# A three-layer graph network on one core: the dense part of layer one split and multiplied one part later

## The diff under test

VectorE splits the unit that is loaded into buffer g in part g + 1, not in part g. TensorE multiplies it three parts after g, not two: the unit of buffer 0 in part 3 of the same turn, and those of buffers 1 and 2 in parts 0 and 1 of the next turn; part 2 has no unit. The degree work keeps its parts, and the loads keep their condition.

```diff
@@ TensorE @@
             def tail(g, turn):
 
-                lag = PARTS // 2
-                of, at = (turn, g - lag) if g >= lag else (turn - 1, g + lag)
+                lag = PARTS - 1
+                of, at = (turn, g - lag) if g >= lag else (turn - 1, g + PARTS - lag)
                 unit = None if isinstance(of, int) and of < 0 else first_unit_at(of, at)
                 if unit is not None:
                     if isinstance(unit, int) and unit == 0:
@@ VectorE @@
             def tail(g, turn):
-                unit = first_unit_at(turn, g)
+                unit = first_unit_at(turn, g - 1) if g > 0 else None
                 if unit is not None:
-                    split_unit(0, g, unit, turn)
+                    split_unit(0, g - 1, unit, turn)
                 if g % 2 == 0 and not (isinstance(turn, int) and turn >= UNIT_TURNS):
                     window_degrees(turn * 2 + g // 2, g // 2)
```

## The program it belongs to

```python
def _sage_conv(x, src, dst, Wl, bl, Wr):
    agg = jax.ops.segment_sum(x[src], dst, num_segments=x.shape[0])
    deg = jax.ops.segment_sum(jnp.ones_like(dst, dtype=x.dtype), dst, num_segments=x.shape[0])
    mean = agg / jnp.maximum(deg, 1.0)[:, None]
    return mean @ Wl + bl + x @ Wr
...
h = jnp.maximum(_layernorm(x, axis=-1), 0.0)
...
h = _sage_conv(h, src, dst, Wl0, bl0, Wr0)
h = jax.nn.relu(_batchnorm(h, g0, b0))
h = _sage_conv(h, src, dst, Wl1, bl1, Wr1)
h = jax.nn.relu(_batchnorm(h, g1, b1))
return x + _sage_conv(h, src, dst, Wl2, bl2, Wr2)
```

## Where the time went without the edit

| | |
|---|---|
| median of 3 runs | 3752.6 us |
| profiled execution | 3760.55 us |
| its span in the trace | 3758.4 us |
| TensorE matmul busy | 3269.8 us (87%) |
| VectorE busy | 1877.9 us (50%) |
| GpSimd busy | 2584.8 us (69%) |
| one gather of 128 rows on GpSimd (L836), 2416 of them | 985 ns mean |
| one product of a dense unit (L1129, planes in area), 5018 of them | 372 ns mean |

### Profiler output for the unedited kernel

How to read it: one execution, slowest core, us unless ns; L and a number is a source line. 1 busy time by engine, 2 the same in 40 slices (tenths; PEclk the granted TensorE clock), 3 DMA queues, 4 the chain that set the end, 5 groups by cost and what they waited for, 6 DMA issues and landing times. The chain is left out here.

```text
span 3758.4 us, 65937 instructions
## 1 busy us (share of the span) xinstructions
PE 3269.8 (87%) x19058; PEld 2182.3 (58%) x19058; DVE 1877.9 (50%) x5255; ACT 718.2 (19%) x1438; POOL 2584.8 (69%) x2650
## 2 busy tenths in 40 slices
PE   3367777776999979899999999999897999999996
PEld 3256553333555557666676666666686655555553
DVE  7678667776788745333333333333282333333333
ACT  1225558883000015200000000000004000000003
POOL 5677776665777740377777777777653777777777
PEclk8577557887999989899898999999798999999995
DMA  5524456667777761866666666666549988889764
GB/s 138 154 86 173 170 193 255 252 264 240 202 199 200 204 212 54 274 186 186 181 189 181 180 183 185 188 181 183 197 127 294 270 234 240 231 236 242 214 182 163
DMA packets 769400, 744.22 MB, mean 198 GB/s; under 512 B 56551, under 2 KB 688249, under 8 KB 763754
## 3 DMA queue, kind: packets, MB, share of 16 engines
q1 hardware_dynamic: 671448, 521.86, 46.2%
q0 software_dynamic: 92832, 219.11, 20.5%
q10 hardware_dynamic: 4978, 1.59, 0.2%
HBM read 568.91 MB, written 173.44 MB: 198 GB/s over the span
## 5 line engine op out<-in xcount | busy, mean ns | idle before, releaser
L836 POOL DMA_INDIRECT ring<-table,idx_now x2416 | 2378.9, 985 | 846.0 <-issue 718.1
L1492 DVE TENSOR_TENSOR big<-big,ps 128x32 f32 (+1 forms) x2416 | 483.8, 200 | 1551.2 <-PE ps L1085 1089.4
L1129 PE MATMUL ps<-area 128*128 128x512 f16 (+2 forms) x5018 | 1075.2, 372 | 1.2 <-ACT big L1011 1.2
L1085 PE MATMUL ps<-onehot,ring 128*128 128x32 f32 x6592 | 880.8, 290 | 193.8 <-DMA ring<-table,idx_now 92.9
L1085 PEld LDWEIGHTS ps<-onehot,ring 128*128 128x128 f32 x6592 | 867.0, 211 | 250.4 <-issue 193.7
L1129 PEld LDWEIGHTS ps<-area 128*128 128x128 bf16 x5018 | 522.2, 108 | 485.2 <-issue 109.2
L947 ACT ACTIVATE idx_now<-idx_all 128x5 int32 (+3 forms) x516 | 106.1, 207 | 2522.8 <-PE ps L1085 2489.4
L1101 PE MATMUL ps<-area 128*128 128x392 f16 (+2 forms) x1808 | 373.8, 364 | 129.2 <-ACT big L961 78.8
L961 ACT ACTIVATE big<-ps 128x784 f16<-128x784 f32 x544 | 419.6, 821 | 131.6 <-PE ps L1101 126.9
L1591 DVE TENSOR_TENSOR area<-ps,area 128x1024 f16<-128x1024 f16 x454 | 392.5, 920 | 40.3 <-PE ps L1101 38.2
L1101 PEld LDWEIGHTS ps<-area 128*128 128x128 f16 x1808 | 174.3, 131 | 304.3 <-ACT big L961 178.5
(11 more groups left out here) (156 smaller groups left out, 1885.1 us busy)
## 6 DMA issues: line engine op xcount, KB each, us to landing
edge_count<-big SPq DMA_DIRECT2D x34, 3136.0 KB, 10.3
area<-edge_count SPq DMA_DIRECT2D x98, 1088.0 KB, 6.7
area<-edge_count SPq DMA_DIRECT2D x98, 640.0 KB
big<-edge_count SPq DMA_DIRECT2D x32, 1280.0 KB
ring<-table,idx_now POOLq DMA_INDIRECT x2416
area<-table SPq DMA_DIRECT2D x98, 256.0 KB
ring<-input SPq DMA_DIRECT2D x98, 256.0 KB, 2.6
input<-ring SPq DMA_DIRECT2D x48, 512.0 KB, 3.8
```

Of the source, the lines that this page charges most:

```text
L836: pool.indirect_dma_start(out=ring[:, g * n + j, 0:width], out_offset=None, in_=table[layer][:, :], in_offset=bass.IndirectOffsetOnAxis(ap ...
L1085: last = nc.tensor.matmul(to[:, m * W:(m + 1) * W], ring[:, k, m * P:(m + 1) * P], onehot[:, k, :], start=True, stop=True)
L1129: last = nc.tensor.matmul(dense_ps(layer, f, b_)[:, 0:wide].rearrange("p (h c) -> p h c", c=PAIR), plane[:, of:of + P], counts[:, at // PA ...
L1492: V.tensor_tensor(sums, sums, step, ALU.add).then_inc(s_acc[layer], 1)
```

## Timing with the edit

About level: a run takes 0.2% less time than it did.

The kernel takes 3747.04 us, the median of 20 runs (3741.29 to 3755.91); the kernel before takes 3754.95 us over the 20 runs beside them (3743.41 to 3766.25). The ratio is 0.998, with a 95% interval of 0.9972 to 0.9988: about 7.5 us of 3755, between 4.5 and 10.5 us.

A forecast was written before the change was run, and what follows sets the result against it. GpSimd's row gathers were taken to set the end of the layer. Its 13.4 us wait in the first dense turn would go, 2.5 us be given back, leaving 11 us gained: 3742 us, between 3735 and 3751.

The forecast's parts named there:

- The idle time turned into a lead: First dense turn: VectorE does part 0's degree work in its 14.9 us idle time; GpSimd's 13.4 us index-set wait goes.
- The term given back: 2.5 us lost again: VectorE's stop for the load in part 1, units landing in succession, gathers stretched by degree work.
- the lead is then kept: After the first dense turn, the remaining 11 us gain stays with the gathers, which keep the lead.
- VectorE still stops for the load: First dense turn: VectorE still waits for the load, now in part 1; counted within the 2.5 us given back.
- the units land one after another: First dense turn: the next units' rows arrive one after another; counted within the 2.5 us given back.
- the later turns bring nothing: Later dense turns: load, split and products all move one part, distances stay, so reordering should gain nothing.
- the split one part later is enough for the whole wait to go: First dense turn: splitting one part later readies part 2's index set before GpSimd's earlier gathers end; all 13.4 us go.
- The way to the slow side: TensorE delays part 2's index set some 2 us in 16 turns: about 20 us lost, 3773 us; slower's chance 0.08.

## Review

### Why the prediction was right, and which term it sized wrongly

In a dense turn VectorE splits the rows of a loaded unit and TensorE multiplies them; the degree work, VectorE's one-hots for the degree count, runs beside that. GpSimd gathers rows by index sets, and each set can be replaced when TensorE has made the sums of a part. The prediction said 3742 us, faster by 11, because VectorE stood idle in front of the first split while the degree work and additions of part 0 lay behind it, and GpSimd at last ran out of index sets. That is the main cause. Before, VectorE waited 14.9 us for the first unit's rows and GpSimd 13.4 us for the index set of part 2. After, they wait 2.2 us and not at all. With the splits moved in the first of the 17 turns alone the kernel was 6.0 us faster (ratio 0.9984, 0.9973 to 0.9995). With everything else of the change, but the splits of the first turn in their old parts, the wait was back at 13.1 us and the time could not be told from that of before (0.9996, 0.9986 to 1.0006).

Point by point:

- The idle time turned into a lead: right. GpSimd began to gather by the index set of part 2 15.7 us after the first row load's issue before, and 3.7 us after. Of the 13.1 us beyond the usual 0.3, 12.0 are gained. The missing 1.1 us is about what two gathers beside the degree work cost, which took 1.36 and 1.50 us where 0.94 is usual.
- The term given back was mis-sized. The prediction took 2.5 us for all of it. In the traces 12.0 us of lead end as 9.6 us at the end of the layer's dense part, but by larger terms that nearly cancel. GpSimd now waits 4.1 and 2.1 us for the sets that parts 0 and 2 of the second turn set free, where it had three small waits: beyond the usual 0.3 us each, 5.6 against 2.4, so 3.2 us lost. It waits 3.1 us more in the later turns. And its gathers take 4.1 us less (355.6 against 359.7). 12.0 - 3.2 - 3.1 + 4.1 = 9.8.
- That the lead is then kept: it was not. The prediction had no term for the stage behind the dense part, and there 3.6 us more are lost: from the first row load to the last copy of that stage the gain is 580.8 - 574.8 = 6.0 us. So 7.1 of the 13.1 us are given back, not 2.5. TensorE's products come a part later, so the last unit's do too, and SyncE issues the next stage's 6 MB load only then; the store of the reciprocal degrees behind it, for which their load back must wait, holds up SyncE for 3.4 us, not 1.6. In the traces of the three kernels with late products it is 3.4 to 3.8 us, in the five others 1.6 to 1.8. That the load is what slows the store is argued from this order; no run moved the load by itself. The timed gain, 7.5 us with an interval of 4.5 to 10.5, holds 6.0 and 9.6 but not the 11 of the forecast; the median of 3747.0 us is inside the range because the range was wide enough for a term almost three times its size.
- That VectorE still stops for the load, and that the units land one after another: right in kind. VectorE waits 3.6 us for the second unit's rows, the degree work of part 2 begins behind that, then the additions of part 2, and these are the last that TensorE waits for before the sums of part 0 that free the next index set. But it waits 0.7 us in all there: the first unit's 30 products, 9.00 us long where later ones take 6.64, stand before the same sums and end at 907.4 us. So most of the 4.1 us wait would be there without this stop.
- That the later turns bring nothing: right. With the later turns' order alone the dense part was 4.0 us shorter in its trace, through shorter gathers, but to the last copy of the next stage it took 582.3 us, against 580.8 and 582.3 in two traces of the kernel before. A higher granted clock of TensorE does not order the times either: over the dense part it was 0.92 before and 0.95 after, but 0.94 with the late products alone, which is the slowest kernel, and 0.93 with the first turn's splits alone.
- That the split one part later is enough for the whole wait to go: not by itself. With the splits of the first turn alone, the first unit's products stood before the sums of part 3 and waited 5.7 us for the unit's counts; GpSimd then waited 9.0 us for the set of part 3. With the products one part later too, the sums come first, and the longest wait is 4.1 us. Yet what the later products save there they cost behind the dense part: with VectorE's half of the change alone the kernel took 3747.7 us (ratio 0.9987, 0.9973 to 1.0), and its gain at the last copy of the next stage was 6.1 us, as large as that of the whole change.
- The way to the slow side was that products packed between the sums of parts 0 and 2 make the index set of part 2 late by 2 us in each turn. Such waits of about 2 us occur, but only now and then. With TensorE's half alone the kernel did lose 17 to 30 us (ratio 1.0063), part of it by another route: the load starts when the products are done, and splits left in their old parts waited for rows 14 times. So the products must not move without the splits, while the splits can move alone.

The gathers' length depends on what VectorE does beside them. A gather that started inside the second degree instruction, two f16 inputs of 1664 columns, took 2.19 us and not 0.94; it ended 0.8 us after that instruction. The Trainium skill, page "SBUF — State Buffer", section "SBUF: two separate sides", says that a VectorE instruction with two SBUF inputs and a GpSimd instruction that reads SBUF contend for one pair of ports, which the one that starts first holds for its whole length while the other is blocked. The trace agrees, by that 2.19 us. The change in length lies there: the 60 to 62 of the 330 gathers that overlap such an instruction take 47.0 us beyond 0.94 us each before, 42.9 after, 41.1 with the later turns' order alone and 53.5 with the late products alone, and all the others together 1.4 to 2.4 us. That the new order shortens them by a better phase against the degree work was not tried apart.

### What to carry to other kernels

An engine that works in program order should not meet the wait for a first load ahead of work that needs nothing of it: in the first turn of a pipeline, which has no earlier turn to hide the load, put the independent work in front. Look for such a wait in the turns at the ends of a loop, follow it through the other engines to the one that paces the stage, and expect part of it to come back at the next wait of the same chain. Measure past the end of the stage as well: a change that moves the last use of a buffer moves the next stage's load, and here that took 3.6 of 9.6 us. When a consumer is moved later and its end releases a buffer, move what waits for the reload as well.

### What the hardware showed that was not expected

- A 128 KB load on ScalarE's queue, issued while a 3136 KB store was under way on SyncE's, was followed 11.3 us later by the split that waited for it, where the same load on SyncE's queue after the store took 895.96 - 893.64 = 2.3 us. The other queue brought the data 1.8 us sooner for the waiting engine, not 10.
- The same 330 gathers took between 354.2 us (the products and splits of the later turns both late) and 365.7 us (the products alone late), with no gather added or removed.
